# An eight-core fp32 graph and expert network: smaller first loads, three output chunks in turn, ScalarE scaling of x, and expert shares sent through DRAM

**Profile.** One profiled execution on the slowest core, in us unless ns is written; L12 is line 12 of the kernel. 1 busy time (PEld: TensorE's weight loads), 2 busy tenths in 40 slices (PEclk: granted clock), 3 DMA queues, 4 the chain that ended last, 5 costly groups with the idle time before them and its releaser, 6 DMA issues.

```text
span 557.3 us, 7163 instructions; the slowest of 8 cores (553.0 to 557.3 us)
## 1 busy us (share of the span) xinstructions
PE 547.5 (98%) x2478; PEld 435.5 (78%) x2478; DVE 407.9 (73%) x776; ACT 346.1 (62%) x510; POOL 186.8 (34%) x175
## 2 busy tenths in 40 slices
PE   8899999999999999999999999999999999999997
PEld 4588878888887888888888888888866665889876
DVE  5565649967778888868786696766559878646897
ACT  3667558866766757756764864455326765728763
POOL 2476659211006032011222110421202341425784
PEclk9999999999999999999999999999999999999999
DMA  8888986898673988996998778795049800950000
GB/s 209 287 298 266 238 309 234 311 311 278 208 277 118 305 281 244 294 326 175 305 297 274 248 275 282 238 270 187 1 144 321 290 1 1 244 210 1 2 1 20
DMA packets 37317, 119.55 MB, mean 215 GB/s; under 512 B 4000, under 2 KB 4768, under 8 KB 37152
## 3 DMA queue, kind: packets, MB, share of 16 engines
q1 hardware_dynamic: 37280, 119.08, 67.3%
HBM read 102.03 MB, written 17.04 MB: 214 GB/s over the span
## 4 chain that ended last, share of the span: by engine, by line
PE 77%; DVE 7%; ACT 5%; DMA 4%; POOL 3%; issue 2%; SPq 1%; ACTq 0%; DVEq 0%; POOLq 0%
PE bank L1334 22%; PE bank L1336 21%; PE bank L1335 21%; PE bank L1417 4%; PE bank L1384 3%; PE bank L1518 3%; DMA raw<-adj_tiles_dram 2%; DMA VM<-x_dram 2%; ACT hT L597 2%; DVE alo L886 1%; ACT ahi L606 1%; PE bank L1374 1%; POOL rs_y L436 1%; DVE XU L1185 1%; DVE hlo L1261 1%
## 5 line engine op out<-in xcount | busy, mean ns | idle before, releaser
L886 DVE TENSOR_TENSOR alo<-raw,ahi 128x1024 fp32r<-128x1024 f32 x127 | 167.0, 1323 | 97.3 <-ACT ahi L606 96.8
L1334 PE MATMUL bank<-ahi,xhi 128*128 128x512 f32 x512 | 202.2, 395 | 3.9 <-DVE alo L886 3.5
L606 ACT ACTIVATE ahi<-raw 128x1024 fp32r<-128x1024 f32 x127 | 133.4, 1056 | 114.5 <-PE bank L1336 105.9
L1335 PE MATMUL bank<-alo,xhi 128*128 128x512 f32 x512 | 199.5, 390 | 0.0
L1336 PE MATMUL bank<-ahi,xlo 128*128 128x512 f32 x512 | 199.4, 389 | 0.0
L1334 PEld LDWEIGHTS bank<-ahi,xhi 128*128 128x128 f32 x512 | 96.1, 188 | 27.1 <-DVE alo L886 5.6
L1336 PEld LDWEIGHTS bank<-ahi,xlo 128*128 128x128 f32 x512 | 96.1, 188 | 20.5
L1335 PEld LDWEIGHTS bank<-alo,xhi 128*128 128x128 f32 x512 | 96.2, 188 | 20.3 <-issue 0.7
L492 POOL TENSOR_SCALAR rs_v<-mv 128x4 f32<-128x4 f32 x7 | 4.2, 607 | 151.4 <-DVE mv L936 151.4
L516 POOL TENSOR_TENSOR phi<-stage,cp 128x512 fp32r<-128x512 f32 x16 | 21.8, 1365 | 86.6 <-DMA stage<-moe_w_dram 86.6
L579 POOL TENSOR_TENSOR hlo<-hfull,hhi 128x512 fp32r<-128x512 f32 (+1 forms) x24 | 31.1, 1325 | 9.6 <-ACT hhi L796 9.6
(11 more groups left out here) (247 smaller groups left out, 814.8 us busy)
## 6 DMA issues: line engine op xcount, KB each, us to landing
raw<-adj_tiles_dram SPq DMA_DIRECT2D x127, 512.0 KB, 6.6
sens<-adj_tiles_dram SPq DMA_DIRECT2D x16, 512.0 KB, 7.3
sens_dram<-sens SPq DMA_DIRECT2D x16, 512.0 KB, 8.9
wt<-sens_dram SPq DMA_DIRECT2D x8, 1024.0 KB, 11.3
stage<-moe_w_dram SPq DMA_DIRECT2D x16, 256.0 KB, 6.5
parts_dram<-phi SPq DMA_DIRECT2D x16, 256.0 KB, 6.8
parts_dram<-plo SPq DMA_DIRECT2D x16, 256.0 KB, 7.7
w1hi<-parts_dram SPq DMA_DIRECT2D x4, 512.0 KB, 20.6
```

The costliest lines, as they stand in the source:

```text
L606: act.activation(ahi[n % R1][:, :], raw[n % A1][:, :], ACT.Copy).then_inc(hi_ready, 1)
L886: dve.tensor_tensor(alo[n % R1][:, :], raw[n % A1][:, :], ahi[n % R1][:, :].bitcast(f32), ALU.subtract).then_inc(lo_ready, 1)
L1334: pe.matmul(dst, whi, mhi, start=start, stop=False)
L1335: pe.matmul(dst, whi, mlo, start=False, stop=False)
```

**Starting point.**

- measured, median of 3 (range): 558.83 us (558.24 to 559.66)
- time of the profiled execution: 559.04 us
- span of its slowest core, core 1 (cores 553.0 to 557.3): 557.3 us
- TensorE busy (share): 547.5 us (98%)
- VectorE busy: 407.9 us (73%)
- ScalarE busy: 346.1 us (62%)
- GpSimd busy: 186.8 us (34%)
- DMA moved: 119.55 MB, mean 215 GB/s
- granted TensorE clock: 1.00 on the core shown

**Task.**

```python
ax = adj @ [layernorm(x) | x2]              # 4096x4096 adjacency, two 128-wide operands
out_b = relu chain of 3 layers of 128x128, for b in (1, 2), on ax_b * (2 + eps_b)
x = x + concat(out_1, out_2) @ Wm.T + bm
x = x + routed_ffn(layernorm(x))            # top 2047 tokens, 128 -> 512 -> 128, gelu
z = layernorm(x)
w = where(adj < 1, exp(-(1/adj - 1)**2 / 0.5), 0)
x = x + w @ (z @ W + B)
z = layernorm(x)
gate = top-2 softmax of z @ Wg.T + bg       # 8 experts
x = x + sum_e gate_e * (relu(z @ W1[e].T + b1[e]) @ W2[e].T + b2[e])   # 128 -> 512 -> 128
```

**Patch.** Group 0 of x and x2 becomes two tiles and is followed by another of two; then come seven groups of four, nine in all, with the loads in other places of the queue and the first two adjacency tiles loaded in halves. The first 12 units go through chunks 0, 1 and 2 in turn, then 16 go through chunks 0 and 1. Chunk 2 accumulates in banks 4 and 5, and the merges of chunks 1 and 2 in bank 6. The work on ones is 17 matmuls instead of 25. The inverse deviation of x is taken by Ln and Exp on ScalarE instead of a power on GpSimd. In the expert stage the eight share matmuls and their ScalarE copies are gone: the transposed shares are stored to DRAM as 8 x 512 and read back, two experts per load, spread over the partitions. The results of the experts rotate over four banks, and the third of the four hidden blocks is emptied by ScalarE instead of VectorE.

```diff
-    XG = [(0, 4), (4, 8), (8, 12), (12, 16), (16, 24), (24, 32)]
-    XG_OF = [next(i for i, (a, b) in enumerate(XG) if a <= g * CT < b) for g in range(NC)]
+    XG = [(0, U1), (U1, CT)] + [(c * CT, (c + 1) * CT) for c in range(1, NC)]
+    NG, XS = len(XG), 5
...
-    ORDER = [(n % 2, n // 2) for n in range(2 * FRONT)] + [(c, p) for c in range(2) for p in range(FRONT, NU1)]
-    ORDER += [(c, p) for c in range(2, NC) for p in range(NU1)]
+    FRONT3, FRONT = NU1 // 4, 3 * NU1 // 4
+    ORDER = [(n % 3, n // 3) for n in range(3 * FRONT3)] + [(c, p) for p in range(FRONT3, FRONT) for c in range(2)]
+    ORDER += [(c, p) for c in range(2) for p in range(FRONT, NU1)] + [(2, p) for p in range(FRONT3, NU1)]
+    ORDER += [(c, p) for c in range(3, NC) for p in range(NU1)]
     HEAD = 1
-    HALVED = 1
-    WARM = 25
+    HALVED = 2
+    WARM = 17
     ENDS = {c + 1: ORDER.index((c, NU1 - 1)) + 1 for c in range(NC)}
-    BASE = {c: {1: ENDS[1], 2: ENDS[2] + 6}.get(c, NU1 * c) for c in range(1, NC)}
+    BASE = {c: {1: ENDS[1], 2: ENDS[2] + 6, 3: ENDS[3] + 4}.get(c, NU1 * c) for c in range(1, NC)}
     LAYERS = {BASE[c] + p: (c, i) for c in range(1, NC) for i, p in enumerate((2, 5, 8))}
     MERGES = {BASE[c] + (11 if c < NC - 1 else 10): c for c in range(1, NC)}
...
         w2lo = sb("w2lo", [P, E, HB, D], f32r)
         cmp = ms[:, 1, 0:15 * T].rearrange("p (s t) -> p s t", s=15)
-        cbs = [ms[:, s, :] for s in range(2)]
+        SG = 2
+        shares = [hspare[:, q * SG * CW:(q + 1) * SG * CW] for q in range(E // SG - 1)] + [ms[:, :, :].rearrange("p b c -> p (b c)")]
+        cbs = [shares[e // SG][:, e % SG * CW:(e % SG + 1) * CW] for e in range(E)]
...
-            return bank[7 if e < E - 1 else 1]
+        def low_order(e):
+
+            return (2, 0, 1) if e == 2 else (0, 1, 2)[:2 if e == E - 1 else KP]
+
+        def y_bank(e):
+            return bank[(5, 0, 7, 6, 5, 0, 7, 5)[e]]
 
...
+        def merge_bank(c):
+
+            return bank[6 if c < 3 else 4]
+
+        hflat = hT[:, :, :].rearrange("p k c -> p (k c)")
+
+        def normed(a, b):
+
...
+            LOAD_AT, STORE_AT = sens_at((7, 11, 16), 0), sens_at((18, 24, 29))
             load_x(0)
-            load_x2(0)
-            X_AT, X2_AT = {1: 1, 4: 2, 6: 3, 9: 4, 15: 5}, {3: 1, 5: 2, 7: 3, 10: 4, 17: 5}
+            X_AT = {2: 1, 3: 2, 8: 3, 11: 4, 14: 5, 17: 6, 20: 7, 22: 8}
+            X2_AT = {2: 1, 4: 2, 9: 3, 12: 4, 15: 5, 18: 6, 21: 7, 23: 8}
+            graph_cols = cols["ffn_w1"][0]
+            WP1_AT = {19: (slice(0, graph_cols), wp_in), 34: (slice(graph_cols, first_cols), ffnw_in)}
...
                         sp.dma_start(raw[n][:, 0:CW], adj_tiles[tile, :, 0:CW]).then_inc(half_in[n], 16)
+                        if n == 0:
+                            load_x2(0)
                         sp.dma_start(raw[n][:, CW:], adj_tiles[tile, :, CW:]).then_inc(adj_in[n], 16)
                     else:
                         sp.dma_start(raw[n % A1][:, :], adj_tiles[tile, :, :]).then_inc(adj_in[n % A1], 16)
+                    if n in X_AT:
+                        load_x(X_AT[n])
                     if n in X2_AT:
                         load_x2(X2_AT[n])
-                    if n in X_AT:
-                        load_x(X_AT[n])
-                    if n == 21:
+                    if n == 10:
                         sp.dma_start(rw[:, :], rows_in[0, :].partition_broadcast(P)).then_inc(rw_in, 16)
-                    if n == 22:
-                        sp.dma_start(wp1[:, :], wpack_in[:, 0:first_cols]).then_inc(wp_in, 16)
+                    if n == 13:
                         sp.dma_start(wp[:, :], wpack_in[:, first_cols:]).then_inc(wp_in, 16)
+                    if n in WP1_AT:
+                        part, arrived = WP1_AT[n]
+                        sp.dma_start(wp1[:, part], wpack_in[:, part]).then_inc(arrived, 16)
                     if n in STORE_AT:
                         store_sens(*STORE_AT[n])
...
                 load_parts(w2hi, w2lo, 1, q, w2_in)
+            sp.wait_ge(cT_ready, 1)
+            sp.dma_start(share_dram[:, :], cTs[0:E, :]).then_inc(share_stored, 16)
+            sp.wait_ge(share_stored, 16)
+            for q in range(E // SG):
+                sp.dma_start(shares[q], share_dram[q * SG:(q + 1) * SG, :].rearrange("e c -> (e c)").partition_broadcast(P)).then_inc(share_in[q], 16)
...
-            def x_scale(i):
-                a, b = XG[i]
-                pool.wait_ge(x_stat, b)
-                own.do(pool.tensor_scalar(rs_v[:, a:b], mv[:, a:b, 1], EPS, None, ALU.add))
-                own.link(pool.tensor_scalar(nmr[:, a:b], mv[:, a:b, 0], -1.0, None, ALU.mult))
-                pool.tensor_tensor(rs_y[:, a:b], rs_v[:, a:b], mhalf[:, 0:1].to_broadcast([P, b - a]), ALU.pow).then_inc(rs1_ready, 1)
-                pool.wait_ge(rs1_ready, i + 1)
-                pool.tensor_tensor(nmr[:, a:b], nmr[:, a:b], rs_y[:, a:b], ALU.mult).then_inc(nmr1_ready, 1)
...
+                s = slice(*XG[g])
                 act.activation(xhi[1][:, s, :], VM[:, s, :], ACT.Copy).then_inc(x2hi_r, 1)
 
+            def x_scale(g):
+                s = slice(*XG[g])
+                if g == 0:
+                    act.wait_ge(eps_set, 1)
+                act.wait_ge(x_stat, XG[g][1])
+                act.activation(rs_v[:, s], mv[:, s, 1], ACT.Ln, bias=cb[:, 2:3]).then_inc(rs1_ready, 1)
+                act.wait_ge(rs1_ready, 2 * g + 1)
...
+
             def x1_high(g):
-                act.wait_ge(nmr1_ready, XG_OF[g] + 1)
-                if g >= 4:
+                a, b = XG[g]
+                if g >= 2:
+                    act.wait_ge(nmr1_ready, g - 1)
+                if g >= 5:
+
                     act.wait_ge(x1lo_r, g - 3)
-                for k in range(CT if g else 0):
-                    t = g * CT + k
-                    act.activation(hT[:, g % 4, k * D:(k + 1) * D], XU[:, t, :], ACT.Identity, bias=nmr[:, t:t + 1],
+                for t in range(a, b) if g >= 2 else ():
+                    act.activation(normed(t, t + 1), XU[:, t, :], ACT.Identity, bias=nmr[:, t:t + 1],
                                    scale=rs_y[:, t:t + 1]).then_inc(x1n_r, 1)
-                act.wait_ge(x1n_r, CT * (g + 1))
-                act.activation(xhi[0][:, g * CT:(g + 1) * CT, :], hT[:, g % 4, :], ACT.Copy).then_inc(x1hi_r, 1)
+                act.wait_ge(x1n_r, b)
...
@@ -707,21 +722,18 @@
                     if n in WEIGHT_AT:
                         sensitivity(*WEIGHT_AT[n])
 
-            X2_HIGH_AT, X1_HIGH_AT = {2: 1, 5: 2, 8: 3, 12: 4, 14: 5}, {3: 1, 7: 2, 10: 3, 13: 4, 15: 5}
-            LATE_HIGH_AT = {21: 6, 23: 7}
...
+            X2_HIGH_AT = {2: 1, 5: 2, 10: 3, 13: 4, 16: 5, 19: 6, 22: 7, 24: 8}
+            X1_HIGH_AT = {3: 1, 5: 2, 11: 3, 14: 4, 17: 5, 20: 6, 23: 7, 25: 8}
+            x_scale(0)
+            hi_start(0)
             x2_high(0)
-            for n in range(HALVED):
+            hi_rest(0)
+            x1_high(0)
+            for n in range(1, HALVED):
                 hi_start(n)
                 hi_rest(n)
...
                     act.wait_ge(down2_done, e - 1)
                 h = own_half(e)
                 for k in blocks:
-                    act.wait_ge(hfull_ready, e * KP + k + 1)
+                    act.wait_ge(hfull_ready, e * HF + k + 1)
                     act.activation(hhi[e % 2][:, k, h], hfull[e % 2][:, k, h], ACT.Copy).then_inc(hhi_ready, 1)
 
...
-            def hidden_last(e):
+            def hidden_late(e, k):
                 h = own_half(e)
-                a = cols["moe_b1"][0] + HB * e + KP
-                act.wait_ge(up2_done, HB * (e + 1))
+                a, n = cols["moe_b1"][0] + HB * e + k, (HB - HF) * e + k - HF + 1
+                act.wait_ge(up2_done, HB * e + k + 1)
                 if e >= 2:
 
-                    act.wait_ge(hlo_last, e - 1)
+                    if k < KP:
+                        act.wait_ge(hlo_ready, KP * (e - 1))
+                    else:
+                        act.wait_ge(hlo_last, e - 1)
                     act.wait_ge(down2_done, e - 1)
-                act.activation(hfull[e % 2][:, KP, h], bank[1 + KP][:, h], ACT.Relu, bias=wp[:, a:a + 1]).then_inc(hfull_last, 1)
-                act.wait_ge(hfull_last, e + 1)
-                act.activation(hhi[e % 2][:, KP, h], hfull[e % 2][:, KP, h], ACT.Copy).then_inc(hhi_last, 1)
-
-            def share(e):
-                act.wait_ge(cb_done, e + 1)
-                if e >= 2:
-
-                    act.wait_ge(y_used, e - 1)
-                act.activation(cbs[e % 2], share_bank(e)[:, :], ACT.Copy).then_inc(cb_ready, 1)
...
+                act.activation(hfull[e % 2][:, k, h], bank[1 + k][:, h], ACT.Relu, bias=wp[:, a:a + 1]).then_inc(hfull_late, 1)
+                act.wait_ge(hfull_late, n)
+                act.activation(hhi[e % 2][:, k, h], hfull[e % 2][:, k, h], ACT.Copy).then_inc(hhi_ready if k < KP else hhi_last, 1)
 
             hidden_high(0)
```

(211 more changed lines are left out.)

135 lines of the change are left out of this document (60 added, 75 removed).

**Forecast.** TensorE, busy for 98% of the span, was taken as the bound, so only its idle time and own instructions could be saved; 1.8 + 2.7 + 1.9 + 0.4 - 0.3 = 6.5 us gave 552.3 us, range 549.8 to 555.6 us.

**After the run.** The edit hardly moved the run time (+0.18%).

The changed kernel took 559.76 us, the median of 20 runs (558.58 to 561.52), against 558.85 us for the kernel before on the same chip. The ratio is 1.0018, with a 95% interval of 1.0011 to 1.0025: slower by about 1 us, where 6.5 us less and a range of 549.8 to 555.6 us had been forecast. The profiled execution took 560.75 us.

A forecast was written before the change was run, and what follows sets the result against it.

The forecast's parts named there:

- The step of the expert stage: Experts at the end: 1.9 us saved on share matmuls, 0.4 us on a wait, less 0.3 us for late shares.
- a late DRAM trip: Expert stage: store and reload of the shares must land before the first combine, near 527 us; 0.3 us taken off.
- The matmul term: Expert stage: eight share matmuls at 0.24 us each leave TensorE's path, 1.9 us saved.
- The term of 0.4 us: Expert stage: the 0.3 us wait ahead of the last blocks goes, with earlier splits and banks no longer tight; 0.4 us saved.
- The strongest way to a slower time: Shares land some 6 us late, holding down(3), and front waits stay: about 560.8 us; slower by over 0.3% given 0.05.
- The front, the waits: After the first unit: three chunks in turn ask for x more slowly, so about 2.7 of 3.5 us waiting returns.
- The front, the start: Half adjacency tile nearly 2 us earlier, first real unit at about 7.8 us instead of 9.64 us: 1.8 us saved.

**Why the forecast was wrong.**

**The main cause.** The kernel became slower because VectorE's new order in the expert stage, together with a second hidden block given to ScalarE, closed a loop longer than TensorE's work. In a round VectorE filled two of an expert's four hidden blocks, ScalarE ran 3.7 us of copies and fills, VectorE made the low part of the last block (1.75 us) and a combine (the scaled result of an expert added up, 1.4 us), and only then came the next expert's fills. From fill to fill that was 7.5 and 7.7 us in two rounds and 6.3 us in the third, which had no combine there, against 5.46 us of TensorE per expert. With nothing changed but VectorE's order, the fills of an expert again ahead of the low part of the one before, the kernel took 555.54 us (0.9941 of before), and the stretch of experts 2 to 7, from the transposes of the shares to the final sums, fell from 36.0 to 32.2 us; it had been 34.0 us before the change.

**How the loop is made up.** It takes the terms together. The same two steps exchanged in the kernel before, where ScalarE fills one block and the combine runs beside ScalarE's work, gave a round of 5.08 us, under the 5.69 us that TensorE needed there with its share matmul, and cost nothing (558.01 us). In the changed kernel, taking the combine out from between the low part and the fills gave a round of 6.3 us, a stretch of 34.4 us and 557.91 us; giving the third block back to VectorE gave 33.86 us and 557.03 us.

**The step of the expert stage.** The forecast took 1.9 us for eight share matmuls and 0.4 us for a wait ahead of the last blocks, less 0.3 us for a late DRAM trip: 2.0 us gained. Measured were 2.1 us lost on six cores and 3.0 and 3.2 us on the other two. What failed was to take TensorE's instructions as the whole path of the stage, and to assume that its waits would shrink because "the splits of the last expert" were "ordered earlier". The order had been read for which piece comes sooner, not added up as a loop. The matmul term by itself was right: with the loop opened the stretch was 1.8 us shorter than before. The term of 0.4 us was misread as well. Before the change core 1 had no idle time ahead of the last blocks, and the 0.3 us stood ahead of the final sums:

```profile
552.37 1.16 PE L1660 MATMUL bank<-ident,acc 128*128 128x128 f32 x8 [0.29 <-DVE acc L1305]
```

With the loop opened TensorE still waited 0.3 us there.

**The DRAM trip.** The strongest way to a slower time was said to be shares landing about 6 us late and a front as before, 560.8 us. The time came near that by luck, for another reason. The first pair of shares landed 6.6 to 9.1 us behind the transposes. On seven cores of the changed kernel the first combine followed the fill ahead of it at once and did not wait for them; on core 7 it waited 0.44 us, with the stretch still at 36.0 us. With the loop opened it waited 1.0 and 1.1 us on two cores of eight, and TensorE behind it 1.4 us, and the stretch was 33.3 and 33.4 us there instead of 32.2 us. The forecast's 0.3 us was the right kind of term, and small for the core that sets the time. In two of the other runs the clock also fell at such a wait, on three cores, whose stretch was 1.6 to 2.7 us longer than on their undisturbed neighbours (on one of them with a second fall in the last expert).

**The front, the waits.** The forecast expected 2.7 of 3.5 us of waits for low parts back. On the slowest core that wait did fall, from 3.5 to 0.5 us. But the 3.5 us was the second longest of eight cores (none at all to 3.6 us, mean 2.1 us, and 1.3 us after the change). TensorE's whole idle time between the first unit and 64 us was 1.97 us in the mean before and 1.29 us after, and the slowest core is not the same from one execution to the next. Taking a row of the slowest core for the whole kernel mis-sized the term of 2.7 us; 0.7 us came back in the mean.

**The front, the start.** The forecast expected the first unit at 7.8 us, 1.8 us earlier. The half adjacency tile did come 1.9 us earlier on core 1, but x2, moved behind it, came at 10.26 us instead of 6.42 us, and the starts spread from 7.5 to 11.6 us, with a mean 0.5 us earlier. The step that failed was to time one of two inputs only: the first unit needs x2 split as well. On seven cores it was x2's low part on GpSimd that released the first unit, and even where x2 had landed in time, its copy now stood behind the adjacency half's on ScalarE, so that the unit started 2.1 us behind that copy's start instead of 1.4 to 1.5 us. Putting the x2 load alone back ahead of the adjacency half, with ScalarE's order left, moved the mean start to 9.43 us and left the time at 559.94 us. With the expert stage left as before, the front's changes as a whole took 558.43 us (0.9990 of before, interval 0.9977 to 1.0003), and started the feed-forward network 1.8 us earlier in the mean of the cores.

**What was left out.** Two ScalarE copies of 0.6 us each and their preparation on GpSimd left the stage of the sum over neighbours with the share matmuls, and that stage went from 29.13 to 28.62 us: 0.5 us gained that no term had. (The expert changes alone gave 28.62 us there, the front alone 29.02 us; which instruction did it was not isolated.) And what a wait can cost through TensorE's clock was not in the sum. In the profiled execution cores 1 and 4 ran the end of the last expert at 1.2 GHz behind waits of 1.69 and 0.66 us, and lost 0.9 and 1.1 us more than the other cores; with the expert changes alone it was 6 of 8 cores. The Trainium skill, "TensorE: Matmul & The Clock Gate", section "HAM oscillation — how this bites in real kernels", describes a loop in which the clock falls each time TensorE waits for a load. The trace shows such a fall behind waits for other engines on these cores, with a granted clock of 1.00 before and 0.50 behind them, and none on the six cores that had the same waits.

Added up for core 1, the slowest in both profiles: 0.85 us gained ahead of the feed-forward network, 0.5 us in the sum over neighbours, 3.0 us lost in the experts, 0.1 us lost at the end. That is the 1.7 us by which its span grew. In the mean of the eight cores the front gave 1.3 us where 4.5 us had been forecast, and the expert stage lost 2.3 us where 2.0 us had been forecast as a gain.

**What to carry to other kernels.**

When engines hand work round in a ring, add up one round: each engine's instructions between two of the same kind, waits left out, and compare it with what the bound engine needs per round. Where the round is the longer of the two, try the fill for the next item ahead of the step that must wait for another engine (worth 3.8 us of the stage here, and nothing in the kernel before, where the round was short), and put work that nobody waits for (a combine, an accumulation) where its engine would wait anyway. When loads are put in another order, time every input of the first unit through its whole chain, and look at the order in which the next engine takes them up. A wait read from the slowest core's page may be far from the mean (3.5 us against 2.1 us here), so read it on all cores before it goes into a sum.

**What the runs showed of the hardware that was not expected.**

- The same subtraction of two SBUF tiles of 128 x 512 on VectorE took 0.68 us when it started ahead of GpSimd's, and GpSimd's then took 1.55 us instead of 1.29 us. It took 1.75 us when GpSimd's had 1.20 us left, and 1.08 us when it had 0.54 us left; it ended 0.55 and 0.54 us behind GpSimd's. The Trainium skill, "SBUF — State Buffer", section "SBUF: two separate sides", says that such instructions of the two engines take a shared port as a lock for their whole length, whichever starts first. The trace agrees with that.
- Of the first loads, the place in the queue counted for more than the size. The first x2 load (128 KB) landed at 5.8 to 10.2 us over the eight cores as third in the queue, 0.47 us behind the adjacency half (256 KB, landed at 4.9 to 6.9 us), and at 3.4 to 4.2 us as second. On core 1 ten more loads were issued behind it until 8.4 us. Why the third is late, and so differently from core to core, was not tried further.
- Two waits of 4.8 us ahead of the first unit (core 1 of the changed kernel, core 7 of the one with the combine moved out) were both followed by a clock of 0.50; on core 1 it was 0.50 between 12 and 14 us and 0.69 between 14 and 16 us, the work on ones before it notwithstanding. Shorter waits there went either way. With the x2 load put first, the clock fell on four cores, at or behind waits of 1.9 to 2.9 us, and not on the other four, with waits of 1.2 to 3.3 us.
- In the last expert TensorE waited 1.5 to 1.7 us and then 0.7 us in all 24 core profiles of the three kernels with the changed expert stage as it was, and the clock fell there on 12 of them. In the 48 core profiles of the other six kernels, with waits of at most 0.8 us there, it fell on none.
